# Reordering the heads of two soft-expert stages in a six-stage kernel

**Profiler page.** One profiled execution on the slowest core, in us unless ns is written; L12 is line 12 of the kernel. 1 busy time (PEld: TensorE's weight loads), 2 busy tenths in 40 slices (PEclk: granted clock), 3 DMA queues, 4 the chain that ended last, 5 costly groups with the idle time before them and its releaser, 6 DMA issues.

```text
span 1001.3 us, 18706 instructions
## 1 busy us (share of the span) xinstructions
PE 777.1 (78%) x5564; PEld 512.1 (51%) x5564; DVE 658.6 (66%) x2367; ACT 507.3 (51%) x1371; POOL 442.9 (44%) x563
## 2 busy tenths in 40 slices
PE   4788983798498960499666979988999899729977
PEld 3678872547288860377651323333333333327757
DVE  4565654775865548856387776877777886566634
ACT  5333331606133323866411466767767677687650
POOL 1047773400277762411156577486585633261100
PEclk9999997895599995699895678999989999959999
DMA  6731113002011113000021342242231200000002
GB/s 154 230 92 49 50 47 99 1 1 84 13 46 52 50 37 82 0 1 1 1 45 32 59 58 37 31 63 34 38 54 31 48 4 3 1 1 1 1 1 84
DMA packets 53426, 42.95 MB, mean 43 GB/s; under 512 B 9861, under 2 KB 48722, under 8 KB 53328
## 3 DMA queue, kind: packets, MB, share of 16 engines
q1 hardware_dynamic: 46784, 31.74, 15.4%
q0 software_dynamic: 4992, 9.32, 3.4%
q10 hardware_dynamic: 1552, 0.70, 0.3%
HBM read 18.27 MB, written 11.40 MB: 30 GB/s over the span
## 4 chain that ended last, share of the span: by engine, by line
PE 42%; DVE 18%; POOL 12%; issue 12%; ACT 9%; DMA 5%; ACTq 1%; DVEq 1%; POOLq 0%; SPq 0%
PE psum L1498 5%; POOL arena L832 4%; DMA result_rows<-arena,scatter_row 3%; PE psum L1269 3%; PE psum L747 3%; DVE half_stats L444 3%; PE psum L1483 2%; DVE cst L1565 2%; PE psum L1232 2%; PE psum L1241 2%; PE psum L1438 2%; PE psum L787 2%; DVE x L694 2%; PE psum L1332 2%; PE psum L799 2%
## 5 line engine op out<-in xcount | busy, mean ns | idle before, releaser
L1565 DVE CUSTOM_DVE_ANT_0 cst<-psum,rot 128x512 bf16<-128x512 f32 (+3 forms) x512 | 219.1, 487 | 64.4 <-PE psum L1470 54.8
L1627 ACT ACTIVATE arena<-psum 128x512 f32<-128x512 f32 (+1 forms) x384 | 178.3, 530 | 51.5 <-PE psum L1483 46.0
L832 POOL DMA_INDIRECT arena<-xhat_rows,gather_row x78 | 76.6, 982 | 148.3 <-DVE gather_row L634 125.2
L1470 PE MATMUL psum<-arena 48*128 48x512 bf16 (+3 forms) x512 | 121.8, 330 | 14.5 <-DVE row_max L1565 10.6
L1483 PE MATMUL psum<-arena 51*128 51x512 bf16 (+3 forms) x512 | 114.9, 315 | 8.8 <-ACT arena L1627 7.1
L1722 POOL TENSOR_SCALAR_AFFINE_SELECT arena<-arena 128x384 f32<-128x384 f32 x128 | 63.6, 521 | 96.4 <-ACT arena L1627 96.4
L1498 PE MATMUL psum<-arena 128*32 128x512 f32 (+3 forms) x1024 | 98.3, 482 | 7.5 <-POOL arena L1725 7.5
L841 POOL DMA_INDIRECT result_rows<-arena,scatter_row x78 | 79.1, 1014 | 30.2 <-issue 22.2
L787 PE MATMUL psum<-arena 128*128 128x128 f32 x624 | 87.5, 286 | 4.2 <-DVE arena L649 4.2
L799 PE MATMUL psum<-arena 128*128 x624 | 89.5, 287 | 0.3
L715 ACT ACTIVATE arena<-psum,gate_b1T 128x128 f32<-128x128 f32 x156 | 48.7, 363 | 68.1 <-PE psum L787 68.1
(11 more groups left out here) (247 smaller groups left out, 1649.1 us busy)
## 6 DMA issues: line engine op xcount, KB each, us to landing
arena<-cut SPq DMA_DIRECT2D x192, 64.0 KB
xhat_rows<-xh SPq DMA_DIRECT2D x16, 256.0 KB, 2.3
arena<-result_rows SPq DMA_DIRECT2D x8, 512.0 KB, 6.0
x<-in_L_attn_x SPq DMA_DIRECT2D x4, 512.0 KB, 7.4
arena<-in_L_ffn_w SPq DMA_DIRECT2D x1, 2048.0 KB, 9.6
out<-x SPq DMA_DIRECT2D x4, 512.0 KB, 3.2
arena<-xhat_rows,gather_row POOLq DMA_INDIRECT x78, 2.5
result_rows<-arena,scatter_row POOLq DMA_INDIRECT x78, 2.3
```

The costliest lines, as they stand in the source:

```text
L832: pool.indirect_dma_start(xg[:, j % AHEAD, :], None, xhat_dram, bass.IndirectOffsetOnAxis(gather_row[:, j:j + 1], 0)).then_inc(gathered[j ...
L1470: mm = pe.matmul(to[:, col:col + (k + 1) * P], q_stack[b % STACKS][rows, h, k * P:k * P + P], k_stack[b % STACKS][rows, h, 0:(k + 1) * P], ...
L1565: last = nc.vector.tensor_tensor_reduce(masked_scores[:, number % 2, col:col + n_keys], frm[:, col:col + n_keys], mask[:, S - n_keys:], 1. ...
L1627: nc.scalar.activation(prob_e[g % 2][:, j, first:last], bank[MAX_BANKS + number % EXP_BANKS][:, 0:last - first], ACT.Exp, scale=DH ** -0.5 ...
```

**Starting point.**

| what | value |
|---|---|
| time, median of 3 | 1003.35 us |
| span of the profiled execution | 1001.3 us |
| PE (TensorE matmul) busy | 777.1 us, 78% |
| DVE (VectorE) busy | 658.6 us, 66% |
| ACT (ScalarE) busy | 507.3 us, 51% |
| POOL (GpSimd) busy | 442.9 us, 44% |
| chain that ended last | PE 42%, DVE 18%, POOL 12%, issue 12%, ACT 9%, DMA 5% |
| POOL `units` products (L1109), 16 | 18.8 us busy, 68.1 us idle ahead of them |
| PE turning of tokens (L1225), 64 | 10.6 us busy, 53.3 us idle ahead of them |

**Computes.**

```python
x = x + 0.5 * ffn(layernorm(x)); x = x + scan(layernorm(x)); x = x + 0.5 * ffn(layernorm(x))
x = x + 0.5 * soft(x);           x = x + attn(layernorm(x)); x = x + 0.5 * soft(x)

def soft(x):                                   # w: mu (128, 16, 16), w1, w2, b1, b2
    xn = layernorm(x) * gamma + beta
    logits = einsum('bnd,des->bnes', l2norm(xn) * scale, l2norm(mu, axis=0))
    dispatch = softmax(logits, axis=1)         # over the 512 tokens of a batch
    combine = softmax(logits over all 256 slots)
    slot_in = einsum('bnd,bnes->besd', xn, dispatch)
    h = gelu(einsum('besd,edh->besh', slot_in, w1) + b1)
    return einsum('besd,bnes->bnd', einsum('besh,ehd->besd', h, w2) + b2, combine)
```

**Modification.** In both stages the head leads group 0, then group 1, through to the start of the pipeline. Groups 2 and 3 are centred wholly on VectorE, and in stage 5 all four groups are. The centring of group 2 comes ahead of the first maxima. The rest of the work of groups 2 and 3 is put ahead of and between `step(0, 0)`, `step(1, 1)` and `step(2, 0)` on VectorE and ScalarE, with one square root for the norms of both groups ahead of `step(2, 0)`. The norms of group 0 and the shift of group 1 come ahead of the statistics of group 3 on VectorE (`take_last`). In attention's last bodies, group 0 is finished and centred behind the statistics of group 1, and group 1 at body B + 1, slot 7. GpSimd multiplies batches 0 to 2 by their norms ahead of scaling group 2.

```diff
--- before.py
+++ after.py
@@ -427,6 +427,7 @@
         stat_sem, var_sem, root_sem, ready_sem = sem("stat"), sem("var"), sem("root"), sem("ready")
         stats_chain = Chain(None, sem("stats_v"))
         after_finish = {}
+        last_take = {}
         first_batch = {}
         taken = set()
 
@@ -693,7 +694,10 @@
                     for t in range(GT * g, GT * g + GT):
                         nc.vector.scalar_tensor_tensor(x[:, t, :], yback[:, t, :], prob[:, t:t + 1], x[:, t, :],
                                                        ALU.mult, ALU.add).then_inc(x_done[n + 1], 1)
-                    stats_after(dve, n + 1, g)
+                    if g == GROUPS - 1 and n + 1 in last_take:
+                        last_take[n + 1](dve)
+                    else:
+                        stats_after(dve, n + 1, g)
 
             def scalar(act):
                 normalise_scalar(act, n, s, at, stored, at["stored"])
@@ -929,18 +933,27 @@
 
 
         BY_ACT = 6
-        MIX_COUNTS = dict(v=0, centered=GROUPS * BY_ACT, centered_v=GROUPS * (GT - BY_ACT), scaled=B, xn=B, squared=T, norm_sqrt=GROUPS, unit_ready=GROUPS, unit=B, turned=T,
+        MIX_COUNTS = dict(v=0, centered=0, centered_v=0, scaled=B, xn=B, squared=T, norm_sqrt=GROUPS, unit_ready=GROUPS, unit=B, turned=T,
...
         mix_sems = {k: sem(f"m_{k}") for k in MIX_COUNTS}
+        def by_act_of(n):
+            return (BY_ACT, BY_ACT, 0, 0) if stages[n - 1] == "f" else (0, 0, 0, 0)
+
         def mix(n):
             s, at = mix_sems, {k: v * stages[:n].count("m") for k, v in MIX_COUNTS.items()}
+            between = stages[n - 1] == "f"
+            by_act = by_act_of(n)
+            for k in range(n):
+                if stages[k] == "m":
+                    at["centered"] += sum(by_act_of(k))
+                    at["centered_v"] += T - sum(by_act_of(k))
 
             def centre_vector(dve, g):
                 dve.wait_ge(ready_sem, GROUPS * n + g + 1)
-                for t in range(GT * g + BY_ACT, GT * g + GT):
+                for t in range(GT * g + by_act[g], GT * g + GT):
                     nc.vector.tensor_scalar(xn[:, t, :], x[:, t, :], mean[:, t:t + 1], rstd[:, t:t + 1],
                                             ALU.subtract, ALU.mult).then_inc(s["centered_v"], 1)
 
@@ -950,24 +963,31 @@
                     tiles = xn[:, TB * b:TB * b + TB, :]
                     nc.vector.tensor_tensor(tiles, tiles, beta[:].unsqueeze(1).to_broadcast([P, TB, D]), ALU.add).then_inc(s["xn"], 1)
 
-            def unit_vector(g):
+            def unit_vector(g, groups=1):
                 norm, unit = st[:, 3, :], st[:, 4, :]
-                c = slice(GT * g, GT * g + GT)
-                nc.vector.wait_ge(s["norm_sqrt"], at["norm_sqrt"] + g + 1)
+                c = slice(GT * g, GT * (g + groups))
+                nc.vector.wait_ge(s["norm_sqrt"], at["norm_sqrt"] + g + groups)
                 stats_chain(nc.vector.tensor_scalar(norm[:, c], st[:, 2, c], 1e-12, None, ALU.max))
                 stats_chain(nc.vector.reciprocal(unit[:, c], norm[:, c]))
-                nc.vector.tensor_scalar(unit[:, c], unit[:, c], mscale[:, 0:1], None, ALU.mult).then_inc(s["unit_ready"], 1)
-
-            between = stages[n - 1] == "f"
+                nc.vector.tensor_scalar(unit[:, c], unit[:, c], mscale[:, 0:1], None, ALU.mult).then_inc(s["unit_ready"], groups)
 
             def front_vector(dve, g):
                 centre_vector(dve, g)
-                if between and g >= 1:
-                    shift_vector(g - 1)
-                if between and g >= 2:
-                    unit_vector(g - 2)
+                if g == 1:
+                    shift_vector(0)
+
+            def take_last(dve):
+                stats_chain.engine = dve
+                if between:
+                    unit_vector(0)
+                    shift_vector(1)
+                else:
+                    shift_vector(1)
+                    unit_vector(0)
+                stats_take(dve, n, GROUPS - 1)
 
             after_finish[n] = front_vector
+            last_take[n] = take_last
 
             def vector(dve):
                 chain = Chain(dve, s["v"], chains["m"])
@@ -976,19 +996,8 @@
                     slots_unit_last(dve, chain)
 
                 stats_chain.engine = dve
-                if between:
-                    shift_vector(GROUPS - 1)
-                    unit_vector(GROUPS - 2)
-                    unit_vector(GROUPS - 1)
-                else:
-                    shift_vector(0)
-                    shift_vector(1)
-                    unit_vector(0)
-                    shift_vector(2)
-                    unit_vector(1)
-                    shift_vector(3)
-                    unit_vector(2)
-                    unit_vector(3)
+                unit_vector(1)
+                stats_finish(dve, n, 2)
 
                 def max_c(b):
                     for j in range(2):
@@ -1026,8 +1035,15 @@
 
                 max_c(0)
                 max_d(0)
+                stats_finish(dve, n, 3)
+                stats_chain.engine = dve
+                shift_vector(2)
                 step(0, 0)
-                for i in range(3):
+                shift_vector(3)
+                step(1, 1)
+                unit_vector(2, 2)
+                step(2, 0)
+                for i in range(1, 3):
                     step(2 * i + 1, 1)
                     step(2 * i + 2, 0)
                 keep_c(7)
@@ -1092,11 +1108,12 @@
 
                 def scaled(g):
                     for b in (2 * g, 2 * g + 1):
-                        if b % 2 == 0:
-                            pool.wait_ge(s["centered"], at["centered"] + BY_ACT * g + TB)
-                        else:
-                            pool.wait_ge(s["centered"], at["centered"] + BY_ACT * (g + 1))
-                            pool.wait_ge(s["centered_v"], at["centered_v"] + (GT - BY_ACT) * (g + 1))
+                        on_act = min(by_act[g], TB * (b % 2 + 1))
+                        on_dve = TB * (b % 2 + 1) - on_act
+                        if on_act:
+                            pool.wait_ge(s["centered"], at["centered"] + sum(by_act[:g]) + on_act)
+                        if on_dve:
+                            pool.wait_ge(s["centered_v"], at["centered_v"] + GT * g - sum(by_act[:g]) + on_dve)
                         tiles = xn[:, TB * b:TB * b + TB, :]
                         pool.tensor_tensor(tiles, tiles, gamma[:].unsqueeze(1).to_broadcast([P, TB, D]), ALU.mult).then_inc(s["scaled"], 1)
 
@@ -1111,17 +1128,20 @@
 
                 scaled(0)
                 scaled(1)
+                units(0)
+                units(1)
+                units(2)
                 scaled(2)
-                units(0)
+                units(3)
                 scaled(3)
-                for b in range(1, B):
+                for b in range(4, B):
                     units(b)
                 pool.memset(hid_diag[:], 0.0).then_inc(s["cleared"], 1)
 
             def scalar(act):
                 def centre(g):
                     act.wait_ge(ready_sem, GROUPS * n + g + 1)
-                    for t in range(GT * g, GT * g + BY_ACT):
+                    for t in range(GT * g, GT * g + by_act[g]):
                         nc.scalar.activation(xn[:, t, :], x[:, t, :], ACT.Identity, bias=shift_by[:, t:t + 1],
                                              scale=rstd[:, t:t + 1]).then_inc(s["centered"], 1)
 
@@ -1133,9 +1153,11 @@
                         if t >= GT:
                             act.wait_ge(s["squared"], at["squared"] + t - GT + 1)
                         nc.scalar.activation(square[:, t % GT, :], xn[:, t, :], ACT.Square, accum_out=st[:, 5, t:t + 1]).then_inc(s["squared"], 1)
-                    act.wait_ge(s["squared"], at["squared"] + GT * g + GT)
-                    c = slice(GT * g, GT * g + GT)
-                    nc.scalar.activation(st[:, 2, c], st[:, 5, c], ACT.Sqrt).then_inc(s["norm_sqrt"], 1)
+
+                def roots(g, groups=1):
+                    act.wait_ge(s["squared"], at["squared"] + GT * (g + groups))
+                    c = slice(GT * g, GT * (g + groups))
+                    nc.scalar.activation(st[:, 2, c], st[:, 5, c], ACT.Sqrt).then_inc(s["norm_sqrt"], groups)
 
                 def copy_xT(b, h):
                     act.wait_ge(s["turned"], at["turned"] + TB * b + TB)
@@ -1177,26 +1199,25 @@
 
                 stats_root(act, n, 0)
                 stats_root(act, n, 1)
-                centre(0)
+                if between:
+                    centre(0)
+                    centre(1)
                 stats_root(act, n, 2)
-                centre(1)
-                if between:
-                    squares(0)
+                squares(0)
+                roots(0)
+                squares(1)
+                roots(1)
+                copy_xT(0, 0)
                 stats_root(act, n, 3)
-                centre(2)
-                if between:
-                    squares(1)
```

(22 more changed lines are left out.)

**Predicted.** It took TensorE to bound the steady pipeline and to be starved at both heads. Stage 3 keeping 1.5 us and stage 5 4.2 made 5.7: 1003.35 - 5.7 = 997.6 us, range 993.0 to 1001.5.

**Effect.** Run time stayed within half a per cent, down by 0.23%.

With the change the kernel took 1001.8 us (median of 20 runs, 999.58 to 1005.87) beside 1004.0 us of the kernel before (20 runs, 1001.41 to 1007.65, and one of 1070.22 that the ratio leaves out as a slow run): a ratio of 0.9977, 95% interval 0.9966 to 0.9988, so about 2.3 us faster where 5.7 were forecast.

A forecast was written before the change was run, and what follows sets the result against it.

The forecast's parts named there:

- Stage 3 starts 7 us earlier and keeps 1.5: Stage 3's head: first maxima near 410 us, 7 us earlier; 5.5 us given back before and in the first steps, 1.5 stay.
- Centring takes 8 x 0.3 = 2.4 us a group on VectorE: Stage 3, group 2's centring ahead of the maxima: 8 tiles at 0.3 us, about 2.4 us, stretched by GpSimd beside it.
- Stage 5's maxima come 9.7 us earlier: Stage 5's head: first maxima near 892 us instead of 901.8, 9.7 us earlier, though attention ends about 1.5 us later.
- Stage 5 gives back 5.5 us like stage 3: Stage 5's start: the same 5.5 us given back as in stage 3, so 4.2 us of the 9.7 stay.
- What the late root costs: Step 2 on ScalarE: a 1.28 us table load for the root, beside 2.3 us of squares; 2.5 us lost there.
- The stages between are unmoved: Between stage 3 and the end of attention: no term in the sum, which counts only 1.5 and 4.2 us kept.
- The strongest way to the other side: Both stages: VectorE and GpSimd stretch each other, two steps stall, some 10 us given back each: 1006 us; slower, chance 0.07.

**Why the prediction was wrong.**

The change made the kernel about 2.3 us faster (1001.8 beside 1004.0 us), because both soft-expert heads reach their first maxima earlier, by 6.64 us in stage 3 and 7.80 in stage 5. Most of it is lost again: 5.00 and 6.35 us in the first steps, to the work of groups 2 and 3 that was put off into them, and 1.51 us in the attention stage between the two. The direction was forecast rightly and the size was not: 5.7 us were forecast where the interval is 1.2 to 3.4, and the time of 1001.8 us lies just above the range of 993.0 to 1001.5 around 997.6.

- *Stage 3 starts 7 us earlier and keeps 1.5.* This held: 6.64 us earlier at the maxima, 1.64 kept. The loss at step 2, the one that makes the logits of batch 3, was set at 2.5 us for squares and a table load on ScalarE and measured 2.42 (from -4.29 to -1.87 us at the logits of batches 2 and 3). Ahead of that the forecast had 3.0 us: 1 us at step 1 for squares, and 2 us that it gives no working for, beside "about 4 us" of VectorE's work ahead of step 0. They measured 2.35 us together. With the late root and seven of eight late squares left out, 2.10 us of it stayed and the chain of waits ran through VectorE's centring and shift, so nearly all of it is VectorE's, and the squares cost 0.1 us at step 1 and not 1.
- *Centring takes 8 x 0.3 = 2.4 us a group on VectorE.* Mis-sized: the group takes 3.09 us. Seven tiles take 0.34 us, overlapping, and the one that meets the start of a GpSimd product takes 1.29 to 1.33. Each of the six groups of eight has one such tile. This was taken up in words ("stretched by GpSimd") and given too little in the sum.
- *Stage 5's maxima come 9.7 us earlier.* This is the step that failed most: they come 7.80 earlier. Attention's last addition was to be late by the 1.5 us of group 0's centring and little more, the rest fitting into 4.03 us of idle time; it is 3.59 us later. Group 0's centring takes 3.13 us of VectorE where two tiles had taken 0.60, and makes the root of the next group's statistics, which ScalarE takes ahead of attention's last copy, 2.52 us late. The turning behind that copy takes 1.94 us at a granted clock of 0.50 (1.2 GHz) where it took 1.07 at 1.00, and adds 0.46. The work on group 1 takes 4.65 us and overruns the idle time by the rest, 0.61. With group 0's centring put behind all those statistics instead, the turning was early and fast again, but the addition came 5.05 us later than before and the maxima only 6.35 us earlier: 9.16 us of work do not fit into 4.03 us.
- *Stage 5 gives back 5.5 us like stage 3.* Under-sized in the change's trace: 6.35. TensorE's granted clock falls from 1.00 to 0.50 in the stretch 921.6 to 925.0, behind a wait of 2.15 us for ScalarE, and the step that holds it takes 9.90 us where it takes 8.38 without the fall. With stage 5 alone reordered the same wait was not followed by a fall, and 5.39 us were given back.
- *What the late root costs.* With a copy in the place of the square root at step 2, and so without the switch of tables, the kernel took 997.58 us: ratio 0.9939 (0.9924 to 0.9954) against 0.9977 for the change. That is 3.8 us of the whole time. In the traces the two stages give back 4.47 us less, about 2.6 of it the two loads and most of the rest the fall of the clock, which did not come then. VectorE's part is 4.06 us and that of the squares 2.84. The Trainium skill, page ScalarE: Activation LUTs, section What ACT_TABLE_LOAD costs, has about 1283 ns for the load and about 1380 ns for a drain, about 2.66 us per switch. The trace agrees on the load, 1.28 us; no row shows a drain, the root starts 1.29 us after the load does, and each step shortened by 1.3 us without it. By the page's figure the estimate would have been 1.4 us more lost in each stage than was seen.
- *The stages between are unmoved.* This was not said but lay in the sum, and it failed: attention is 1.51 us longer up to its last but one addition. The burst of copies that opens it runs at 0.117 us a packet where it ran at 0.080, and TensorE waits 4.6 us for it. Ten instructions with nothing to wait for, added to VectorE's program in the kernel before, did the same: attention 2.09 us longer, ratio 1.0022 (1.0006 to 1.0039). With the programs of VectorE, ScalarE and GpSimd padded under the new order, so that the later blocks lie as before, it was 0.31 us longer. So this loss goes with where the program lies, and not with the new order; by what path is open. It is also part of why stage 3 reordered alone gained nothing measurable (1.0001, 0.9986 to 1.0015) though its own stretch was 1.80 us shorter.

The sum of the trace: stage 3 -1.64, its end -0.45, attention +1.51, stage 5 -1.45, the end -0.27, together -2.29 us with rounding. Against the forecast of -1.5 and -4.2 the two missing pieces are stage 5 (2.75 us, 1.90 of it at the maxima and 0.85 in the steps) and attention (1.51). The two ends, which the forecast had at nothing, return 0.72.

The strongest way to the other side named late squares and table loads that stall the steps, and a later end of attention. The mechanism was there; each stage gave back 5.0 to 6.35 us, not 10.

**What to carry to other kernels.**

Starting a pipeline early pays only as far as the deferred work fits the idle time of each engine in the first steps: here 14.4 us of earlier start left 3.1. Count that work per engine and per step, with the price of an operation where another engine works beside it (here 3.09 us for a group that was counted at 2.4). Put nothing that switches ScalarE's table into a loop that has none: the late root alone was worth 3.8 us of the time. Taking it with the earlier roots, or computing it elsewhere, would be the next thing to try; no run here did. When a stage that was not touched becomes longer, compare its DMA rates and the program's size before you seek a reason in the change: ten idle instructions moved this kernel by as much (0.22%) as the change itself (0.23%).

**What the runs showed of the hardware.**

A VectorE operation from SBUF to SBUF with one tensor input (128x128 float32, 0.34 us) took 1.29 to 1.33 us when it began within 0.1 us of the start of a GpSimd product, about the 1.27 to 1.31 us of the product. The view of the line has the shortest, the median and the longest (ns):

```profile
L957 DVE TENSOR_SCALAR arena<-x,st x52: 331/340/1327, 390.2 to 900.9; 128x128 f32<-128x128 f32 x52
```

The Trainium skill, page SBUF — State Buffer, section SBUF: two separate sides, calls the port pair that the two engines share an exclusive lock, held for a whole instruction while the other engine "fully blocks"; the trace agrees, at one product's length for each meeting in six groups of eight tiles.

The rate of attention's first copies went with the place of the engines' programs: 0.080, 0.097, 0.115 and 0.117 us for each packet of about 1 KB in four kernels (before, the change padded, before with ten instructions, the change) with the same copies at the same distances. Ten instructions on an idle engine cost attention 2.09 us. By what path a fetch of 8 KB does that was not found.

TensorE's granted clock fell to its lower level behind a wait of 2.15 us at step 2 of stage 5 in the change, at 921.6 us. In stage 3 of the same execution the same wait of 2.15 us was not followed by a fall. The traces with the late root hold nine such waits of 2.15 or 2.16 us, and two of them were followed by a fall, at 1.5 us each.
